# ScalarE issues its load of x behind GpSimd's second constant instead of ahead of the wait for the first

### What does this kernel compute?

```python
# x, ctx: (2, 128, 256)
q = layernorm(x)                                     # over 256 features
score = sigmoid(einsum('bdn,bdm->bnm', q, ctx) / sqrt(128))
x = x + einsum('bvn,bnm->bvm', ctx, score)
h = layernorm(x).reshape(256, 256)                   # 256 tokens
p = softmax(h @ gate_weight.T)                       # 32 experts
w = top8(p) / sum; drop those with w * alpha < 0.05 (keep the best if none is left); w /= sum
out = x + sum_e (silu(h @ Wg[e].T) * (h @ Wu[e].T)) @ Wd[e].T * w[:, e]   # inner size 96
```

### What was edited?

ScalarE's wait on the semaphore that counts GpSimd's constants moves ahead of its transfer of x of batch 1, and it waits for a count of 2 instead of 1. GpSimd raises the count after minus_half and again after fallback; its order is unchanged.

```diff
+            act.wait_ge(consts_ready, 2)
             act.dma_start(x_sb[:, 1, :], x_d[1]).then_inc(x_loaded[1], 16)
-            act.wait_ge(consts_ready, 1)
             nc.scalar.activation(spare[:, 0:1], minus_half[:], ACT.Sigmoid)
             turned_ctxt(0)
```

### Where does the old version spend its time?

One profiled execution on the slowest core, in us unless ns is written; L12 is line 12 of the kernel. 1 busy time (PEld: TensorE's weight loads), 2 busy tenths in 40 slices (PEclk: granted clock), 3 DMA queues, 4 the chain that ended last, 5 costly groups with the idle time before them and its releaser, 6 DMA issues.

```text
span 69.2 us, 1312 instructions; the slowest of 8 cores (68.1 to 69.2 us)
## 1 busy us (share of the span) xinstructions
PE 65.1 (94%) x484; PEld 60.1 (87%) x484; DVE 47.2 (68%) x102; ACT 39.1 (56%) x67; POOL 39.3 (57%) x38
## 2 busy tenths in 40 slices
PE   3999999999999999999999999999999999999940
PEld 1277883599999999999999999999999999999930
DVE  1084248721898997999999999969997594640040
ACT  3502690699999978995096979393561933210000
POOL 4033007999999999999999999998000000000000
PEclk9999999999999999999999999999999999999998
DMA  0827899899999999999304030000000000000012
GB/s 0 232 66 133 297 400 308 303 265 334 332 345 336 348 342 348 295 345 329 133 9 152 25 132 0 0 0 9 0 0 0 0 0 0 0 9 0 0 65 87
DMA packets 4758, 10.34 MB, mean 150 GB/s; under 512 B 784, under 2 KB 1552, under 8 KB 4752
## 3 DMA queue, kind: packets, MB, share of 16 engines
q1 hardware_dynamic: 4464, 10.00, 45.2%
q10 hardware_dynamic: 288, 0.26, 1.1%
HBM read 9.99 MB, written 0.26 MB: 148 GB/s over the span
## 4 chain that ended last, share of the span: by engine, by line
PE 91%; DVE 3%; POOL 1%; issue 1%
PE gu_ps L382 50%; PE out_ps L396 25%; PE out_ps L407 4%; PE gu_ps L300 3%; PE gu_ps L314 3%; PE gu_ps L321 3%; PE out_ps L339 1%; PE out_ps L307 1%; POOL rstd L725 1%; DVE xn L552 1%; DVE stats L535 1%; PE out_ps L328 1%; DVE y_sb L715 1%; PE out_ps L348 0%; DVE zeros L669 0%
## 5 line engine op out<-in xcount | busy, mean ns | idle before, releaser
L382 PE MATMUL gu_ps<-xnt_s,gu_s 128*128 128x256 f32 x288 | 36.4, 284 | 0.0
L382 PEld LDWEIGHTS gu_ps<-xnt_s,gu_s 128*128 128x128 f32 x288 | 35.2, 192 | 0.0
L721 POOL TENSOR_TENSOR gu_s<-gu_raw,gu_s 128x512 fp32r<-128x512 f32 x24 | 33.4, 1428 | 0.0
L396 PE MATMUL out_ps<-down_s,hid_s 128*128 128x256 f32 x144 | 18.6, 283 | 0.0
L396 PEld LDWEIGHTS out_ps<-down_s,hid_s 128*128 128x128 f32 x144 | 17.9, 192 | 0.0
L439 ACT CAST gu_s<-gu_raw 128x1024 fp32r<-128x1024 f32 (+1 forms) x13 | 12.6, 979 | 0.0
L532 DVE TENSOR_TENSOR down_s<-down_raw,down_s 128x512 fp32r<-128x512 f32 x12 | 11.8, 1008 | 0.0
L480 ACT CAST hid_s<-gu_ps 128x512 fp32r<-128x512 f32 x10 | 5.9, 587 | 7.5 <-DVE gu_ps L662 7.5
L470 ACT ACTIVATE gu_ps<-gu_ps 128x512 f32<-128x512 f32 x10 | 5.9, 590 | 5.2 <-PE gu_ps L382 5.2
L654 DVE TENSOR_TENSOR gate_w<-gu_ps,cw 128x512 f32<-128x512 f32 x10 | 6.8, 680 | 2.2 <-ACT gu_ps L470 2.2
L662 DVE TENSOR_TENSOR gu_ps<-gu_ps,gate_w 128x512 f32<-128x512 f32 x10 | 7.0, 698 | 1.0 <-PE gu_ps L382 0.8
(11 more groups left out here) (72 smaller groups left out, 42.4 us busy)
## 6 DMA issues: line engine op xcount, KB each, us to landing
gu_raw<-in_gu SPq DMA_DIRECT2D x11, 512.0 KB, 10.9
down_raw<-in_down SPq DMA_DIRECT2D x12, 256.0 KB, 10.8
gu_raw<-in_gu SPq DMA_DIRECT2D x2, 256.0 KB, 6.5
ctx_sb<-in_ctx SPq DMA_DIRECT2D x2, 128.0 KB, 3.9
x_sb<-in_x SPq DMA_DIRECT2D x1, 128.0 KB, 2.8
x_sb<-in_x ACTq DMA_DIRECT2D x1, 128.0 KB, 3.0
out<-y_sb SPq DMA_DIRECT2D x1, 128.0 KB, 2.0
out<-y_sb ACTq DMA_DIRECT2D x1, 128.0 KB, 1.8
```

What stands on the lines that cost most here:

```text
L382: last = nc.tensor.matmul(out[:, tile * TOK:(tile + 1) * TOK], gu_weights(s, i, m, half, tile), xnt_s[:, j, m, :], start=(n == 0), stop=(n ...
L396: last = nc.tensor.matmul(out_ps[:, t, 0:H], hid_s[:, s % HID_S_SLOTS, i, at:at + P], down_part(s, j)[:, tile * H:(tile + 1) * H], start=( ...
L721: return nc.gpsimd.tensor_tensor(out, whole, hi.bitcast(F32), ALU.subtract)
```

### How fast was the old version?

| what | value |
|---|---|
| time, median of 3 runs (lowest, highest) | 76.98 us (71.19 to 77.07) |
| time of the profiled execution, slowest core | 70.96 us |
| its span on the profiled core 7 | 69.2 us |
| spans of the 8 cores | 68.1 to 69.2 us |
| TensorE busy, share of the span | 65.1 us, 94% |
| TensorE in the chain that ended last | 91% |
| bytes moved on the core | 10.34 MB |

### What was expected?

It took TensorE to be the chain where the change acts: products of zeros until 3.93 us, then adding x until 5.71. Both delays end in slack, summing to 0.0 us, so 76.9 us, range 70.7 to 77.3.

### Faster or slower?

Run time went up by 7.4%.

| | kernel before | changed kernel |
|---|---|---|
| executions in the first measurement | 6 | 6 |
| each, us | 71.19, 71.65, 76.8, 76.98, 77.07, 77.08 | 76.56, 76.58, 76.65, 76.77, 76.89, 78.62 |
| median, us | 76.89 | 76.71 |
| span of the traced execution, us | 69.2 | 74.9 |
| mean granted clock of its 8 cores | 0.994 to 1.0 | 0.834 to 0.840 |

The medians are the same to 0.2 us. The ratio that was reported is 1.0738 with a 95% interval of 1.0678 to 1.0797, which says slower. It is formed from the executions near each kernel's fastest: five of the changed kernel (mean 76.69 us) against two of the kernel before (71.19 and 71.65, mean 71.42), and 76.69 / 71.42 is 1.074. So the number to explain is why this kernel had no execution near 71 us.

What follows compares the result with a forecast made beforehand.

Steps and rivals of the forecast that it cites:

- The issue time: ScalarE's issue of x of batch 1: held from 0.75 until near 1.05 us, 0.30 later; table load 1.18 to 1.48.
- The landing of x of batch 1: From 3.75 to about 4.05 us; VectorE's second statistics read it first at 4.31, leaving 0.26 us of slack.
- The sum of 0.0 us: Total on the kernel's path: the delays of the load and of ScalarE's table load both end in slack.
- The prediction's strongest rival: x of batch 1 queues behind first ctx transfer, delaying TensorE's chain: about 1.5 us more, 78.5; unlikely, 3% slower by over 2%.
- The price of 1.5 us: Added time if x of batch 1 landed over 2 us late and TensorE's whole chain with it: 78.5 us.

### Why was the prediction right on the wiring and wrong on the comparison?

**The main cause of the measured outcome is TensorE's granted clock, not the moved load.** In the traced execution of the changed kernel all eight cores stepped from a clock of 1.0 to 0.81 near 10 us; in that of the kernel before none did. At the granted clock of 0.81 a matmul of the expert products takes 133.3 ns instead of 120.0, which over 432 of them is 5.8 us; the spans differ by 5.7. The ratio of 1.074 sets executions with the fall against the kernel before's two without it. Run again as it is, beside the kernel before, the changed kernel had a median of 71.35 us against 71.65 on one chip (ratio of the executions near the fastest 0.9966, 0.9912 to 1.002), where few clocks fell, and 76.86 against 76.92 on another (0.9993, 0.9969 to 1.0016), where most fell. At equal clock the change makes no difference that these runs can tell from zero.

**Where the prediction failed.** It forecast no change, 76.9 us, and gave 94% to no change, "compared like with like", and treated the two levels of the kernel before, 71 and 77 us, only as a reason for a wide range. It never asked what the levels were, nor what the reported ratio would be if one kernel was seen at both levels and the other at one. The range of 70.7 to 77.3 us did hold the median of 76.71, but it was drawn over both levels, so that the median lay near 76.9 says nothing for the mechanism. The failed step is the tacit one that the measurement would compare equal clocks. In the sum a difference of clock between the two kernels stood at nothing, without a reason; it measured 5.7 us between the two traced spans, and made the ratio 1.074. The page of the kernel before already held the hint: its profiled execution took 70.96 us with every core's mean clock at 0.994 or more while two of its three timed ones took 77.

**The issue time.** ScalarE's issue of x of batch 1 was to move from 0.75 to 1.05 us, and it did; its table load moved by 0.31 us, and ScalarE was still idle for 3.12 us before its next real use. Right.

**The landing of x of batch 1.** Predicted near 4.05 us, 0.30 later than before, ahead of its first reader at 4.31. Half right: from issue time and transfer time it landed at 3.53 us before and 3.83 after, means of the eight cores of the two first traces, so the 0.30 us is right. But the reader moved too: on four of the changed kernel's eight traced cores VectorE's second statistics still follow the first batch's work back to back, 0.75 us after the first ones, as on all eight cores before. On the other four they begin 0.83, 0.86, 0.98 and 1.42 us after them, so the slack was used up there: the first statistics had started sooner. In absolute time the second statistics start at 3.49 to 4.45 us, no later than the 3.67 to 4.50 of before. But the slack can run out: in the trace of a variant whose load was issued at 1.06 us too, with ScalarE's table load put first, the load took 3.54 us on one core and stands in the chain that ended last there.

**The sum of 0.0 us.** A small term seems to be missing. x of batch 0 no longer starts its transfer alongside a second one, and in these traces it lands sooner: VectorE's first statistics start at 3.32 and 3.74 us in two traces of the kernel before (means of the 8 cores) and at 3.06, 3.09 and 2.94 in three of the changed one. The products with the scores start at 8.06 and 8.19 us against 7.71, 7.82 and 7.85, and the expert products at 13.22 and 13.35 against 13.00, 12.98 and 13.15. So some 0.2 to 0.3 us is gained at the start in these traces. Two variants don't make it firmer: with the load issued at 0.86 us the three starts are 3.11, 8.03 and 13.19 us, with it at 1.06 and the table load put first 3.11, 7.90 and 13.06. That the missing neighbour is what speeds up x of batch 0 is argued, not shown. That x of batch 0 can matter is shown: in one of the two traces of the kernel before, its load stands in the chain that ended last on three of the eight cores, where it took 3.1 to 3.4 us. The end shows less: the median span of cores that kept their clock was 69.0 us in the 35 executions of the kernel before on the one chip, 68.8 in the changed kernel's 12 and 68.9 in each variant's. In the changed kernel's trace without a fall TensorE waits near 22 us for the routing weights, 1.1 us on one core and 0.7 on another, since ScalarE had waited 0.58 and 0.53 us for weights to land; the chain goes back to a load issued at 4.47 us. The kernel before has smaller waits of this kind in one of its two traces (0.3 us at most). Two or three traces are too few to price the rest.

**What would have made it slower.** The prediction's strongest rival was x of batch 1 queuing behind ctx and landing over 2 us late. Its condition wasn't met: with x of batch 1 issued at 1.05 us, the first ctx transfer is issued behind it, at 1.17 us in the kernel before and 1.16 in the changed one. (The price of 1.5 us on the forecast of 76.9 gives 78.4; the 78.5 is reckoned from the kernel before's 76.98.) Nor was the landing late: in the changed kernel's first trace it landed 2.3 us after its issue on the slowest core, and 3.4 us after it at the worst of the eight.

**What stays open.** Why all 24 pairs fell in the changed kernel's first six executions isn't shown. In the same measurement the kernel before had two executions of six near 71 us, and none of the four pairs of its traced one fell; on the chip where most pairs fell it had no such execution among 17. So the two kernels met different odds in the first measurement: either chip or moment differed (on which chips they ran isn't on record), or it was a rare draw, or this kernel falls more often in some condition that the later runs didn't meet. The first fits the spread between the two chips best, and no run here tests it. The three executions of the changed kernel with one core at a mean clock of 0.954 to 0.976, among 12 on one chip and none among its 18 others, have no explanation here. Why a pair of cores falls in one execution and not in the next, and why one chip had 9% of the kernel before's pairs fallen and another 79%, wasn't found. Whether the kernel can shift that share at all isn't excluded either: 2 of 48 against 16 of 188, and 42 of 48 against 54 of 68, are too close and too few to show an effect in either direction. Nor are the granted clocks of the kernel before's six executions in the first measurement on record, so its four near 77 us are put down to the fall by their time alone.

### What carries over to other kernels?

Look at the granted clock of every core before explaining a difference: a kernel whose executions lie at two levels must be compared within a level, and a ratio of each kernel's fastest executions is void when one of them never showed the faster level. When the spread in the kernel before (here 5.9 us) is far larger than anything the diff can move (here 0.3 us of issue time), run both kernels again on one chip, beside each other, before looking for a mechanism. When a load is held back, ask also what the one ahead of it gains; here that was some 0.2 to 0.3 us at the start, and not firmly shown.

### What did the runs show of the hardware?

**A third clock, and it comes by pairs.** With TensorE busy for 1.00 us of each us, the granted clock stepped from 1.0 to 0.81 near 10 us and held there to the end of the products. Core 7 of the kernel before was as busy up to 11 us and kept 1.0. In every execution with a fall, cores 0 and 1, 2 and 3, 4 and 5, or 6 and 7 fell together; with cores 2 and 3 at 0.84 and 0.839 in the mean, cores 0 and 1 ran on at 1.0. The page "TensorE: Matmul & The Clock Gate" of the Trainium skill, in the part "Seeing it yourself", states a peak-current limit that takes a whole die to 13/16 of the clock when three or more of its cores run dense matmuls. The level agrees with the traces, 13/16 being 0.8125. The extent doesn't: here it was a pair, and on one chip 172 of 188 pairs of the kernel before kept a mean clock of 0.993 or more with all eight cores running the same products. The measurement decides.

**The fall costs less than the clock.** At 0.81 a rate set by the clock alone would take 1 / 0.81 = 1.23 times as long; the matmuls took 133.3 / 120.0 = 1.11 times. At full clock something else limits them in part, and the traces don't name it.

**ScalarE's queue runs ahead of its table load.** A transfer that stands behind an activation in the program was issued at 1.06 us, while the activation's table load ran from 0.74 to 2.02 and the activation itself at 2.04. Here the place behind an activation in the program didn't hold the load back.
